# Normalised tiles through DRAM token by token, and their transposes moved into the FFN

### What does this kernel compute?

```python
def layer(x):                                   # x: 4096 x 1024, f32
    h = layernorm(x)
    q, k, v = split(h @ Wqkv + bqkv, 3)
    q = q / norm(q); k = k / norm(k)
    kv = sum(k * v, over tokens)                # 1 x 1024
    x = x + (q * kv) @ Wout + bout
    z = layernorm(layernorm(x)) * ln1_g + ln1_b
    y = gelu(z @ ternary(w1).T + b1)            # 4096 wide
    y = layernorm(y) * ln2_g + ln2_b
    return x + y @ ternary(w2).T + b2
```

### Which lines change?

The normalised tile is no longer transposed at once. It is stored to DRAM as it is, token by token; a whole group is loaded back, TensorE transposes it in four rounds of eight 128x128 blocks, and ScalarE evicts each round in two 128x512 pieces with ln1_g and ln1_b. Group 0 is transposed in the last four tiles of the second stage, group 1 in the four `y2_mm` of group 0, and each later group between the `product` blocks of the group in front. Where the transposes' PSUM bank stood, the queries get a third bank from group 1 on. `z1T` then holds one transposed group (slot 2) and one loaded group (slot 3). The second operation of VectorE's `rstd` gets another form.

```diff
-    zs_d = nc.dram_tensor("zscr", [4 * 128, 8 * 512], BF16, kind="Internal").ap()
+    zs_d = nc.dram_tensor("zscr", [T, D], BF16, kind="Internal").ap()
...
-    qps = [q0ps, q1ps]
+    qps = [q0ps, q1ps, q2ps]
...
-        return qps[e % 2][:, :]
+        return qps[e % 2 if s == 0 else (8 * s + e - 8) % 3][:, :]
...
+            def store_z(t):
+                sy.wait_ge(z1d.h, t + 1)
+                zst[t % 2].inc(sy.dma_start(out=rows(zs_d, t),
+                                            in_=z1[:, (t % 2) * D:(t % 2 + 1) * D]), 16)
+
+            def load_z(g):
+                for k in range(2):
+                    sy.wait_ge(zst[k].h, 16 * (2 * g + 2))
+                if g == 0:
+                    sy.wait_ge(qmm.h, 8 * (ZIN + 1))
+                else:
+                    sy.wait_ge(ztd.h, 4 * g)
+                zld.inc(sy.dma_start(
+                    out=zgroup(ZIN).rearrange("p (i d) -> p i d", i=4),
+                    in_=zs_d[g * 512:(g + 1) * 512, :].rearrange("(i p) d -> p i d", p=128)), 16)
...
                 if t >= 2:
-                    sc.wait_ge(zpm.h, t - 1)
+                    sc.wait_ge(zst[t % 2].h, 16 * (t // 2))
...
+            def z_evac(g, n, src):
+                sc.wait_ge(ztd.h, 4 * g + n + 1)
+                for c in (2 * n, 2 * n + 1):
+                    zad.inc(sc.activation(out=zmoving(ZT, c),
+                                          in_=src[:, (c % 2) * 512:(c % 2 + 1) * 512],
+                                          func=AF.Identity,
+                                          scale=cols[:, C_G1 + c:C_G1 + c + 1],
+                                          bias=cols[:, C_B1L + c:C_B1L + c + 1]))
...
                 square(32 * g + 31)
+                if g + 1 < NG:
+                    z_evac(g + 1, 0, zt3)
...
                 if g + 1 < NG:
+                    for n in range(1, 4):
+                        z_evac(g + 1, n, zt3)
...
-                if k >= 8:
+                if k in (8, 9):
                     te.wait_ge(qrd.h, k - 1)
-                elif k >= 6:
+                elif k >= 11:
+                    te.wait_ge(qrd.h, k - 2)
+                elif k in (6, 7):
                     te.wait_ge(qrd.h, k - 5)
...
+            def z_transposes(g, n, dst):
+                if n == 0:
+                    te.wait_ge(zld.h, 16 * (g + 1))
+                if g == 0 and n == 0:
+                    te.wait_ge(qrd.h, 8 * NG)
+                if n >= 1:
+                    te.wait_ge(zad.h, 8 * g + 2 * n)
+                elif g >= 1:
+                    te.wait_ge(gld.h, 32 * g)
+                for c in (2 * n, 2 * n + 1):
+                    for i in range(4):
+                        o = (c % 2) * 512 + i * 128
+                        mm = te.transpose(out=dst[:, o:o + 128], in_=ztok(i, c),
+                                          identity=identb[:, :])
+                ztd.inc(mm)
...
-                if t >= 1:
-                    z_transposes(t - 1)
+                if s + 1 == NG:
+                    z_transposes(0, i, zt2)
...
                 if m == 0:
-                    te.wait_ge(zev.h, 4 * g + 4)
-                    if g >= 4:
-                        te.wait_ge(zld[g - 4].h, 16)
+                    te.wait_ge(zad.h, 8 * g + 8)
...
+                    if m == 16:
+                        z_transposes(1, i, zt3)
...
+            zround = [(1, 1), (2, 1), (4, 1), (6, 1)]
...
+                    if (p, u) in zround and g + 1 < NG:
+                        z_transposes(g + 1, zround.index((p, u)), zt3)
...
-                rsd.inc(dv.scalar_tensor_tensor(out=st[:, 13:14], in0=st[:, 12:13],
-                                                scalar=-1.0, in1=st[:, 15:16],
-                                                op0=ALU.mult, op1=ALU.mult))
+                rsd.inc(dv.tensor_scalar(out=st[:, 13:14], in0=st[:, 12:13],
+                                         scalar1=st[:, 15:16], scalar2=-1.0,
+                                         op0=ALU.mult, op1=ALU.mult))
...
-                if t == NT - 1:
-                    rstd(NT + t)
-                if t >= 1:
-                    z_evac(t - 1)
-                if t < NT - 1:
-                    rstd(NT + t)
                 for h in halves[t][2:]:
                     clip2(h)
+                rstd(NT + t)
```

More of the change, by code:

```diff
@@ L182, in build_program @@
     q1ps = p2.enter_context(nc.psum_tensor("q1ps", [128, 512], F32))
-    zps = p2.enter_context(nc.psum_tensor("zps", [128, 1024], BF16))
+    with nc.psum_tensor("zt2", [128, 1024], BF16) as zt2:
+        pass
+    q2ps = p2.enter_context(nc.psum_tensor("q2ps", [128, 512], F32))
     patt = [p2.enter_context(nc.psum_tensor(f"patt{i}", [128, D], F32)) for i in range(2)]
     p2.close()
-    qps = [q0ps, q1ps]
+    qps = [q0ps, q1ps, q2ps]
     p3 = ExitStack()
+    with nc.psum_tensor("zt3", [128, 1024], BF16) as zt3:
+        pass
     y1p0 = p3.enter_context(nc.psum_tensor("y1p0", [128, 512], F32))
@@ L218, in build_program @@
     qmm = S("qmm"); qrd = S("qrd"); nad = S("nad"); qnm = S("qnm"); qns = S("qns")
-    atm = S("atm"); xbd = S("xbd"); x2d = S("x2d"); rsd = S("rsd"); r2d = S("r2d"); z1d = S("z1d"); zpm = S("zpm")
-    zev = S("zev"); q2d = S("q2d")
+    atm = S("atm"); xbd = S("xbd"); x2d = S("x2d"); rsd = S("rsd"); r2d = S("r2d"); z1d = S("z1d")
+    q2d = S("q2d")
     y1d = S("y1d"); gld = S("gld"); sqd = S("sqd"); aqd = S("aqd"); h4d = S("h4d"); asd = S("asd")
     smm = S("smm"); vr2 = S("vr2"); sd2 = S("sd2"); y2d = S("y2d"); od = S("od")
-    zst = [S(f"zst{i}") for i in range(4)]
-    zld = [S(f"zld{i}") for i in range(4)]
+    zst = [S(f"zst{i}") for i in range(2)]
+    zld = S("zld"); ztd = S("ztd"); zad = S("zad")
     td = S("td"); ssd = S("ssd"); y2r = S("y2r")
@@ L339, in vbuf @@
         return kb4[:, 3 * D:4 * D] if j == 1 else vb[:, :]
-    def zslot(g):
-        return g if g < 4 else 2 + g % 2
+    ZT, ZIN = 2, 3
     def zgroup(slot):
@@ L352, in zblock, with ztok @@
         o = (n // 4) * 4096 + c * 512 + (n % 4) * 128
+        return z1T[:, o:o + 128]
+    def ztok(i, c):
+        o = ZIN * 4096 + i * D + c * 128
         return z1T[:, o:o + 128]
@@ L441, in _ @@
             for t in range(NT - 4):
+                store_z(t)
                 sy.wait_ge(x2s[t % 4].h, 16 * (t // 4 + 1))
-                sy.wait_ge(z1d.h, t + 1)
                 load_x(NT + t + 4)
-                if t % 4 == 1 and 4 <= t // 4 - 1 < 7:
-                    store_z(t // 4 - 1)
+                if t == 16:
+                    load_z(0)
+            for t in range(NT - 4, NT):
+                store_z(t)
             for k in range(4):
                 sy.wait_ge(x2s[k].h, 16 * (NT // 4))
-            sy.wait_ge(z1d.h, NT)
             for t in range(4):
                 x2l[t].inc(sy.dma_start(out=x2slot(t), in_=rows(x2_d, t)), 16)
-            sy.wait_ge(zpm.h, NT)
+            for k in range(2):
+                sy.wait_ge(zst[k].h, 16 * (NT // 2))
             sell.inc(sy.dma_start(out=selb[:, :], in_=sel_d.ap()), 16)
             b2l.inc(sy.dma_start(out=beta2b[:, :], in_=b2_d.broadcast_to([128, D])), 16)
-            store_z(6)
-            store_z(7)
+            load_z(1)
             for k, t in enumerate(stores):
@@ L463, in _ @@
                     x2l[t % 4].inc(sy.dma_start(out=x2slot(t), in_=rows(x2_d, t + 4)), 16)
[L464 to L469, removed]
+                if k % 4 == 3 and k // 4 + 2 < NG:
+                    load_z(k // 4 + 2)
             for k in range(4):
@@ L742, in _ @@
                     round2(h)
+                if s + 1 == NG:
+                    z_evac(0, i, zt2)
             ln_std(2 * NT - 1, 1.0 + EPS, cst[:, 1:2])
@@ L902, in column_sums @@
                     csm.inc(mm)
-            def z_transposes(t):
-                te.wait_ge(z1d.h, t + 1)
-                if t >= 1:
[L907 to L913, removed]
+            def z_transposes(g, n, dst):
[13 more added lines that the diff above has]
+                ztd.inc(mm)
             def query_norms(s):
@@ L986, in y1_mm @@
                                    lhsT=w1q[:, c * H + m * 128:c * H + (m + 1) * 128],
-                                   rhs=zmoving(zslot(g), c),
+                                   rhs=zmoving(ZT, c),
                                    start=(c == 0), stop=(c == 7))
@@ L1046, in _ @@
                     y1_mm(g, m)
-                    if g == 0 and m == 2:
-                        z_transposes(NT - 1)
                     if g == 0 and m == 8:
@@ L1225, in clip2 @@
                                          op1=ALU.max, saturate=False))
[L1227 to L1236, removed]
             def residual(s, i):
@@ L1306, in _ @@
                 stats(NT + t)
-                if t == NT - 1:
-                    rstd(NT + t)
-                if t >= 1:
-                    z_evac(t - 1)
-                if t < NT - 1:
-                    rstd(NT + t)
                 for h in halves[t][2:]:
```

(8 more changed lines are left out.)

### What did one profiled run look like?

The page is one execution under the profiler, slowest core; times in us unless marked ns, Lnnn a source line. Parts: engine busy times, 40 slices in busy tenths (PEclk is TensorE's granted clock), DMA queues, the critical chain, the costliest instruction groups (busy, mean ns, idle before and its releaser), DMA issues.

```text
span 1413.2 us, 22549 instructions; the slowest of 8 cores (1406.8 to 1413.2 us)
## 1 busy us (share of the span) xinstructions
PE 1373.0 (97%) x6724; PEld 641.7 (45%) x6724; DVE 1016.5 (72%) x1707; ACT 722.8 (51%) x1134; POOL 599.6 (42%) x425
## 2 busy tenths in 40 slices
PE   7999999999999899999999999999999999999998
PEld 2444444444444443444444444444444444444443
DVE  2787898789999798898566566566566566566565
ACT  2677887457777664630650650750750750750740
POOL 2232333565666452680550650650650650650640
PEclk9999999999999899999999999999999999999999
DMA  9998889747777872202001201201201101102101
GB/s 185 253 273 258 279 233 257 167 141 214 252 222 240 219 241 102 93 1 90 31 1 45 75 31 48 73 30 46 75 31 54 66 31 58 62 1 67 54 1 60
DMA packets 52689, 164.62 MB, mean 116 GB/s; under 512 B 6101, under 2 KB 6105, under 8 KB 51545
## 3 DMA queue, kind: packets, MB, share of 16 engines
q1 hardware_dynamic: 20312, 78.13, 17.9%
q10 hardware_dynamic: 27650, 76.66, 17.5%
q0 software_dynamic: 4608, 8.39, 3.9%
HBM read 133.80 MB, written 37.75 MB: 121 GB/s over the span
## 4 chain that ended last, share of the span: by engine, by line
PE 71%; DVE 8%; DMA 8%; DVEq 5%; issue 3%; ACT 3%; ACTq 1%
PE y1p L985 30%; PE y2p L1011 21%; PE kvps L804 8%; DMA wst<-w2t 4%; PE y2p L1038 4%; DMA wst<-w1t 3%; DVE z1T L1230 2%; PE y1p L1011 2%; PE y2x L1011 2%; DVEq L1246 1%; DVEq L1083 1%; DVE xr L1242 1%; DMA kb<-w1t 1%; DVE w2q L1222 1%; DVE stA L1081 1%
## 5 line engine op out<-in xcount | busy, mean ns | idle before, releaser
L985 PE MATMUL y1p<-z1T,w1q 128*128 128x512 bf16 x2048 | 445.6, 380 | 3.1 <-ACT h4r L761 3.1
L761 ACT ACTIVATE h4r<-y1p,cols_sb,mc 128x512 bf16<-128x512 f32 x256 | 198.9, 777 | 367.2 <-PE y1p L985 361.1
L554 POOL TENSOR_TENSOR accq<-accq,sqb 128x512 f32<-128x512 f32 x248 | 329.9, 1330 | 120.7 <-ACT sqb L752 117.3
L985 PEld LDWEIGHTS y1p<-z1T,w1q 128*128 128x128 fp8e4 x2048 | 200.5, 98 | 246.5 <-issue 7.0
L1329 DVE TENSOR_SCALAR h4T<-h4r,cols_sb 128x512 bf16<-128x512 bf16 x256 | 111.2, 434 | 180.5 <-ACT h4r L761 180.3
L804 PE MATMUL kvps<-wkv,z1T 128*128 128x512 bf16 x1024 | 231.6, 385 | 4.3 <-DVE z1T L1114 2.3
L1344 DVE TENSOR_TENSOR y2x<-y2x,h4r 128x512 f32<-128x512 f32 x237 | 163.8, 691 | 0.8
L551 POOL COPY accq<-sqb 128x512 f32<-128x512 f32 x8 | 5.3, 666 | 361.2 <-ACT sqb L752 361.2
L752 ACT ACTIVATE sqb<-h4r 128x512 f32<-128x512 bf16 x256 | 157.6, 619 | 0.2 <-POOL accq L554 0.2
L804 PEld LDWEIGHTS kvps<-wkv,z1T 128*128 128x128 bf16 x1024 | 99.6, 99 | 123.5 <-issue 13.4
L486 POOL TENSOR_TENSOR acc<-acc,vb 128x1024 f32<-128x1024 f32 x31 | 73.2, 2361 | 177.8 <-DVE vb L1143 173.8
(11 more groups left out here) (145 smaller groups left out, 1789.8 us busy)
## 6 DMA issues: line engine op xcount, KB each, us to landing
xr<-x SPq DMA_DIRECT2D x64, 512.0 KB, 5.6
wst<-w2t ACTq DMA_DIRECT2D x32, 512.0 KB, 6.7
x2scr<-xr ACTq DMA_DIRECT2D x32, 512.0 KB, 4.0
wst<-w2t ACTq DMA_DIRECT2D x64, 256.0 KB, 4.5
x2r<-x2scr SPq DMA_DIRECT2D x32, 512.0 KB, 4.1
out<-x2r SPq DMA_DIRECT2D x32, 512.0 KB, 4.5
wst<-w1t ACTq DMA_DIRECT2D x26, 512.0 KB, 6.8
wst<-w1t ACTq DMA_DIRECT2D x24, 256.0 KB, 4.1
```

Source lines behind the costliest of these rows:

```text
L554: aqd.inc(gp.tensor_tensor(out=a, in0=a, in1=b, op=ALU.add))
L761: gld.inc(sc.activation(out=h4r[:, (m % 4) * 512:(m % 4 + 1) * 512], in_=y1p[m % 2][:, :], func=AF.Gelu, scale=mc[:, 0:1], bias=cols[:, C_ ...
L985: mm = te.matmul(out=y1p[m % 2][:, :], lhsT=w1q[:, c * H + m * 128:c * H + (m + 1) * 128], rhs=zmoving(zslot(g), c), start=(c == 0), stop= ...
```

### How long did it take before?

| | before |
|---|---|
| three runs, us | 1416.88, 1444.73, 1653.29 (median 1444.73) |
| the profiled execution, us | 1414.97 |
| its span on the slowest core, us | 1413.2 (cores 1406.8 to 1413.2) |
| TensorE (PE) busy, us | 1373.0 (97%) |
| VectorE (DVE) busy, us | 1016.5 (72%) |
| ScalarE (ACT) busy, us | 722.8 (51%) |
| `z_evac`, VectorE, 256 of 128x128 bf16, us | 66.8 |
| GELU eviction, ScalarE, 128x512 f32, mean ns of one | 777 |
| chain that ended last, by engine | PE 71%, DVE 8%, DMA 8% |

### What did the forecast say?

It took TensorE to set the pace in both query stage and FFN. From the profiled 1414.97 us, -12.6 + 12.6 - 5.1 - 1.5 + 2 gave about -4.6, or 1410; leaning slightly above, it predicted 1412 us, range 1400 to 1434.

### Did it help?

Slower: a run takes 0.93% more time than it did.

| | before | after |
|---|---|---|
| median of 7 runs, us | 1416.88 | 1433.58 |
| ratio to before, 95% interval | | 1.0093 [1.0074, 1.0111] |
| the profiled execution, us | 1414.97 | 1427.06 |
| its span on the slowest core, us | 1413.2 | 1425.5 |
| VectorE / ScalarE busy, us | 1016.5 / 722.8 | 949.4 / 771.3 |

The account below looks back on a forecast made before the run.

Parts of the forecast that it names:

- The transposes cost 0.45 us a round (eight of 128x128) wherever they stand; the FFN pays 28 rounds, 12.6 us: FFN: 28 rounds of eight transposes arrive on a TensorE without a gap and add 28 x 0.45 = 12.6 us.
- At the seam 2 us are lost: Start of the FFN: its first matmul waits for ScalarE's two evictions of the last transposes, about 2 us with hand-over.
- In the query stage TensorE sets the pace, and 12.6 us of transposes are won there: Query stage: TensorE works without a gap, 7.35 us between two token tiles; 28 rounds leaving save 12.6 us.
- Of the 7.2 us of waits for query chunks, 5.1 are one wait at the start, where nothing changes: Query stage: TensorE waited 7.2 us for ScalarE's query chunks; 5.1 us in one wait, placed at the start, stays.
- VectorE's relief wins nothing: VectorE loses 66.8 us of evictions, but TensorE was not waiting for it, so no time was counted as won.
- TensorE's wait for tiles not yet normalised, 5.1 us, is won, and the third bank gives back 1 to 2 us: Query stage: groups loaded long before transposing end a 5.1 us wait; a third query bank may return 1 to 2 us.
- The strongest way to the other side, 1428 us: ScalarE, fed by transfers, keeps the stage at its old pace: Query stage stays at 7.35 us a tile, its 12.6 us not won, the FFN still pays: about 1428 us.

### Why was the prediction wrong?

I predicted 1412 us (1400 to 1434) as the likeliest, a gain of about 3 from the profiled 1414.97 us; the kernel was slower, by a factor of 1.0093, the profiled execution by 12.1 us. The median, 1433.58, lay at the edge of the range. The main cause: the transposes moved into an FFN in which TensorE had no gap, where they cost 10.6 us (864.1 to 874.7), and the second stage, the query stage, which they left, did not get shorter (254.2 to 253.0), because its pace was set by weights that reached ScalarE late, two loads in flight at a time, and no longer by TensorE. With a third load in flight (a fourth slot for weights) and nothing else changed, the stage took 229.9 us where the change took 250.4 on the same chip, and the kernel 0.9908 of the one before.

- *The transposes cost 0.45 us a round (eight of 128x128) wherever they stand; the FFN pays 28 rounds, 12.6 us.* Right. A group's period grew by 1.78 us, seven times that is 12.5, less 1.9 at the seam, where the query stage meets the FFN. With one block a round instead of eight the FFN took 863.1 us, where the whole change took 874.1 on that chip.
- *At the seam 2 us are lost.* The wait for ScalarE's evictions was 2.01 us, as said, but the wait for the GELU behind it fell from 2.07 to 0.57 and a round left the first group (0.45), so that the seam cost nothing.
- *In the query stage TensorE sets the pace, and 12.6 us of transposes are won there.* This step failed. I took the pace from a stretch of two token tiles without a gap. Over the whole stage a group of four tiles took about 32 us, not four times 7.35 and 0.8 for the query norms, 30.2, and ScalarE already waited 19 us for weights on the slowest core. With the transposes gone, tiles inside a group did come every 6.91 us; TensorE then stood at the group's border for query chunks, which ScalarE evicts in order behind the weight halves (loads of 256 KB that it rounds). ScalarE's wait for weights rose from 19 to 45 us on the slowest cores.
- *Of the 7.2 us of waits for query chunks, 5.1 are one wait at the start, where nothing changes.* This was read wrongly. The wait stands at 484.59 us, at a group's border far inside the stage, right behind a weight half for which ScalarE had waited 5.33 us, and after it the granted clock was 0.50. In the trace of the kernel before (start, us, what, the wait in brackets; last a stretch with the busy us of PE, PEld, DVE, ACT and POOL, granted clock, DMA share, GB/s):

```profile
482.48 0.81 ACT L674 ACTIVATE r<-wst,cst,mc 128x512 int8<-128x512 f32 x1 [5.33 <-DMA wst<-w2t]
...
484.59 1.01 PE L936 MATMUL patt<-wout_sb,qT 128*128 128x512 bf16 x2 [5.13 <-ACT sq L695]
...
484.60:490.00 5.40, 5.40 (x17) 2.79 (x17) 4.33 (x5) 2.78 (x4) 3.82 (x2) 0.50 0.80 252
```

The whole chain that decided the result, a late weight, a late chunk, an idle TensorE, a low clock, stood there once before the change.

- *VectorE's relief wins nothing.* Right as far as it went, but it moved a wait: ScalarE no longer waited for VectorE's statistics (28 us before between 310 and 530 us, 2 after) and waited for weights instead (19 and 45); the two make some 47 us both times.
- *TensorE's wait for tiles not yet normalised, 5.1 us, is won, and the third bank gives back 1 to 2 us.* The first wait did vanish. But the waits for query chunks grew from 7.2 to 18.8 us on the slowest cores, and took it back.
- *The strongest way to the other side, 1428 us: ScalarE, fed by transfers, keeps the stage at its old pace.* The number came out (1427.06 in the profiled execution), and ScalarE's weights were what held the stage, though by waits at the groups' borders and not tile by tile; my sum gave it too little weight. One term was in neither account: after the longer waits the granted clock fell to 0.50, the 1.2 GHz level, and the clock loss rose from 5.1 to 11.7 us a core. With the fourth slot it was 4.9. On this the Trainium skill, "TensorE: Matmul & The Clock Gate", Part 1, says that "the default state is throttled, and activity releases the throttle"; the trace agrees: 3.9 us of waiting, then 4.4 us at 0.50.

How much of the wait for weights is due to the added bytes, and how much to ScalarE's earlier demand, is only bounded. With an eighth of the z bytes (the stores and loads of normalised tiles) 27 us of the wait were left on a core at full clock. That was on another chip than the full bytes, and the share was not measured side by side.

Open is also what the change is worth beside the fourth slot, for the slot was not tried in the kernel before. An estimate: seven groups of 30.2 us, the shortest in that kernel's trace, and a last one of 27.1 make 238.5 us, 15.7 less than its stage took; change and slot together won 11.1 us (1413.33 to 1402.21). So the slot alone might have won as much.

### What carries over to other kernels?

Before counting work taken from the busiest engine as won, measure the stage's pace over whole periods, not over a gapless stretch, and find what ends the waits at the period's border; a helper engine that works in order passes every late load on to whoever stands behind it. When one engine is relieved, compare the pace at which the next one asks for loads with the time to landing over the loads in flight. Here, by an estimate, two loads of 4.9 us give one per 2.45 us at best, while ScalarE, with three weight halves a tile of 6.91 us, wants one per 2.30; three loads of 6.0 us give one per 2.0, and the third load in flight turned 1.0076 into 0.9908. And moving work into a stage where its engine never waits costs its full time there, whatever happens where it left.

### What did the runs show of the hardware?

- A third weight load in flight made each load land later (6.0 us against 4.9, 5.4 in the fourth slot) and the stage 20 us shorter. The Trainium skill, "DMA: Bandwidth & Descriptors", "Latency and other measured facts", has a lighter memory load mean a smaller fixed cost of a transfer; the runs agree in direction, with 4.5 us at an eighth of the z bytes, but do not tell a fixed cost from the transfer itself.
- The load of the first whole group of normalised tiles, 1 MB, which landed in 12.2 us, is seen in the pace: the group in which it runs took 35.5 us as a mean of the cores after the change, 31.8 before, where no such load stands, and 30.8 with the fourth slot, where the groups around it took 28.4. With the slot and an eighth of the z bytes that group too took 28.4, on the four cores at full clock.
- On one of the chips the granted clock was 0.81, between the two levels, for about half of each group, on cores without waits, with the fourth slot in place; that kernel won nothing there (1425.03 us against 1423.02), and 1% on the other chip. The Trainium skill, "TensorE: Matmul & The Clock Gate", Part 1, tells of a current limiter that takes a whole die to 13/16 of the clock under dense matmuls. The level agrees with 0.81; the cores of a die didn't share it throughout, since cores 6 and 7 had it for two stretches of some 15 us and cores 4 and 5 for as long in nearly every group; and in the FFN, where TensorE is as busy, all eight showed 1.00 from 600 to 1380 us.
